# Sparse products of a graph layer: state tables with 2 KB pieces per store, four store buffers, and the product by W moved out of the layer turn

## The edit

The rows of the state tables are laid out partition by partition (row `p * 200 + tile` for place `p` of a tile, before `tile * 128 + p`). A store of four tiles then writes four neighbouring rows, 2 KB, for each partition, where it wrote four pieces of 512 B. `Y` has four buffers instead of two, with a semaphore each. In the turn, the leaky step writes its result into `zt`, two groups ahead of the product; ScalarE copies it to `HTR`; TensorE makes only the product by W+I. The product by W and its bias add are done in the first round of the layer (`k == 0`), group by group, with a second copy by ScalarE (`inner_act`). The number of gathers and their tiles stay.

```diff
-        Y = sb("Y", [P, U, D])
+        Y = sb("Y", [P, RG, D])
...
-        EMPTY = TE + 1
+        EMPTY = (TE + 1) * T
...
+        def rows_of(tab, tile):
+
+            return tab.rearrange("(p t) f -> p t f", t=T)[:, bass.ds(tile, GR), :]
+
         def l1_store(sp, l, k):
             n0 = rounds(l, k + 1)
-            with sp.Fori(0, IT) as i:
-                for h in range(2):
-                    sp.wait_ge(l_ev, 2 * (n0 + i) + h + 1)
-                    sp.dma_start(tab_out(k)[bass.ds((U * i + GR * h) * P, GR * P), :]
-                                 .rearrange("(j p) f -> p j f", p=P), group_of(Y, h)).then_inc(l_tab[h], 16)
+            for i, q in group_loop(sp):
+                sp.wait_ge(l_ev, 2 * n0 + NG * i + q + 1)
+                sp.dma_start(rows_of(tab_out(k), RG * i + GR * q), group_of(Y, q)).then_inc(l_tab[q], 16)
...
+        def two_ahead(eng, one, two):
+
+            for q in range(2):
+                one(0, q)
+            for i, q in group_loop(eng):
+                if not (isinstance(i, int) and i == LI):
+                    one(i + (q + 2) // NG, (q + 2) % NG)
+                two(i, q)
...
         def turn_act(act, l):
...
+            def scaled(i, q):
+                h, f = q % 2, IT * (l - 1) + half(i, q)
+                steady(act, f)
+                act.wait_ge(l_h[h], f)
+                nc.scalar.activation(UR[h][:], zt_of(i, q), ACT.Identity, scale=scol[:, 0:1],
+                                     bias=tcol[:, 0:1]).then_inc(l_u[h], 1)
+
+            def kept(i, q):
+                h, f = q % 2, IT * (l - 1) + half(i, q)
+                steady(act, f + 1, f, IT * (l - 1))
+                act.wait_ge(l_h[h], f + 1)
+                act.wait_ge(l_hz[h], f)
+                act.wait_ge(l_z[h], IT * (l - 1))
+                nc.scalar.copy(HTR[h][:], zt_of(i, q)).then_inc(l_hc[h], 1)
+            two_ahead(act, scaled, kept)
 
         def turn_dve(dve, l):
...
+            def leaky(i, q):
+                h = q % 2
+                dve.wait_ge(l_u[h], IT * (l - 1) + half(i, q) + 1)
+                nc.vector.scalar_tensor_tensor(zt_of(i, q), UR[h][:], 0.01, UR[h][:], ALU.mult,
+                                               ALU.max).then_inc(l_h[h], 1)
+
+            def first_state(i, q):
+                h = q % 2
+                dve.wait_ge(l_hz[h], IT * (l - 1) + half(i, q) + 1)
+                dve.wait_ge(l_tab[q], 16 * (slot_uses(q) * round_no(l, 0) + i))
+                nc.vector.tensor_tensor(group_of(Y, q), PS[:, HZB[h], :, :], wide(bias, P, GR),
+                                        ALU.add).then_inc(l_ev, 1)
+            two_ahead(dve, leaky, first_state)
 
         def turn_pe(pe, l):
...
+            for i, q in group_loop(pe):
+                h = q % 2
+                pe.wait_ge(l_hc[h], 2 * IT * (l - 1) + half(i, q) + 1)
+                pe.wait_ge(l_ev, 2 * rounds(l, 0) + NG * i + q - 1)
+                for j in range(GR):
+                    ins = nc.tensor.matmul(PS[:, HZB[h], j, :], HTR[h][:, j, :], wplus[:], start=True, stop=True)
+                ins.then_inc(l_hz[h], 1)
+
+        def inner_act(act, l):
+            for i, q in group_loop(act):
+                h, n = q % 2, IT * (l - 1) + NG // 2 * i + q // 2
+                steady(act, IT * l, n)
+                act.wait_ge(l_hz[h], IT * l)
+                act.wait_ge(l_z[h], n)
+                nc.scalar.copy(HTR[h][:], zt[:, bass.ds((RG * i + GR * q) * D, GR * D)]
+                               .rearrange("p (s f) -> p s f", f=D)).then_inc(l_hc[h], 1)
...
         def l1_dve(dve, l, k):
...
+                if inner(l, k):
+                    n = IT * (l - 1) + NG // 2 * i + q // 2
+                    dve.wait_ge(l_z[h], n + 1)
+                    nc.vector.tensor_tensor(zt[:, bass.ds(tile * D, GR * D)].rearrange("p (s f) -> p s f", f=D),
+                                            PS[:, ZB_[h], :, :], wide(bias, P, GR), ALU.add).then_inc(l_za[h], 1)
...
         def l1_pe(pe, l, k):
...
+                if inner(l, k):
+                    n = NG // 2 * i + q // 2
+                    pe.wait_ge(l_hc[h], 2 * IT * (l - 1) + IT + n + 1)
+                    pe.wait_ge(l_za[h], IT * (l - 1) + n)
+                    for j in range(GR):
+                        ins = nc.tensor.matmul(PS[:, ZB_[h], j, :], HTR[h][:, j, :], wmat[:], start=True, stop=True)
+                    ins.then_inc(l_z[h], 1)
```

More of the change, by code:

```diff
@@ L624, in _ @@
                 link(dve, "dve", nc.vector.tensor_tensor(qf, qf, has, ALU.add))
-                link(dve, "dve", nc.vector.scalar_tensor_tensor(cum, qf, float(P - TE), cum, ALU.mult, ALU.add))
+                link(dve, "dve", nc.vector.tensor_scalar(cum, cum, float(T), None, ALU.mult))
+                link(dve, "dve", nc.vector.scalar_tensor_tensor(cum, qf, float(1 - TE * T), cum, ALU.mult, ALU.add))
                 link(dve, "dve", nc.vector.tensor_scalar(has, deg[:, 1, :], 0.5, None, ALU.is_gt))
-                link(dve, "dve", nc.vector.tensor_scalar(cum, cum, 1.0 - EMPTY, None, ALU.add))
+                link(dve, "dve", nc.vector.tensor_scalar(cum, cum, float(T - EMPTY), None, ALU.add))
                 link(dve, "dve", nc.vector.tensor_tensor(cum, cum, has, ALU.mult))
                 link(dve, "dve", nc.vector.tensor_scalar(cum, cum, float(EMPTY), None, ALU.add))
-                link(dve, "dve", nc.vector.tensor_tensor(cum[0:1, 0:1], cum[0:1, 0:1], has[0:1, 0:1], ALU.subtract))
-                link(dve, "dve", nc.vector.tensor_scalar(cum[0:1, 0:1], cum[0:1, 0:1], 1.0, None, ALU.add))
+                link(dve, "dve", nc.vector.scalar_tensor_tensor(cum[0:1, 0:1], has[0:1, 0:1], -float(T),
+                                                                cum[0:1, 0:1], ALU.mult, ALU.add))
+                link(dve, "dve", nc.vector.tensor_scalar(cum[0:1, 0:1], cum[0:1, 0:1], float(T), None, ALU.add))
                 nc.vector.tensor_copy(lp_i, cum).then_inc(s_lp, 1)
@@ L862, in build @@
         l_got = pool_sems("l_got", RG)
-        l_tab, l_u, l_h, l_z, l_hz = (sems("l_" + n, 2) for n in "tab u h z hz".split())
+        l_u, l_h, l_hc, l_z, l_za, l_hz = (sems("l_" + n, 2) for n in "u h hc z za hz".split())
+        l_tab = sems("l_tab", NG)
         def tab_in(k):
@@ L870, in tab_out, with round_no, slot_uses, group_loop @@
             return tabs[2] if k < 0 else tabs[k % 2]
+        def round_no(l, k):
+            return l * NL + k - 1
+        def slot_uses(q):
+            return LI + (1 if q < LREM else 0)
+        def group_loop(eng):
+            with eng.Fori(0, LI) as i:
+                for q in range(NG):
+                    yield i, q
+            for q in range(LREM):
+                yield LI, q
         def rounds(l, k):
@@ L880, in zt_group @@
             return zt[:, bass.ds((U * i + GR * h) * D, GR * D)].rearrange("p (s f) -> p s f", f=D)
+        def rows_of(tab, tile):
+            return tab.rearrange("(p t) f -> p t f", t=T)[:, bass.ds(tile, GR), :]
         def l1_store(sp, l, k):
             n0 = rounds(l, k + 1)
-            with sp.Fori(0, IT) as i:
-                for h in range(2):
-                    sp.wait_ge(l_ev, 2 * (n0 + i) + h + 1)
-                    sp.dma_start(tab_out(k)[bass.ds((U * i + GR * h) * P, GR * P), :]
-                                 .rearrange("(j p) f -> p j f", p=P), group_of(Y, h)).then_inc(l_tab[h], 16)
+            for i, q in group_loop(sp):
+                sp.wait_ge(l_ev, 2 * n0 + NG * i + q + 1)
+                sp.dma_start(rows_of(tab_out(k), RG * i + GR * q), group_of(Y, q)).then_inc(l_tab[q], 16)
         def l1_gather(pool, l, k):
             g0 = 2 * rounds(l, k)
-            steady(pool, 16 * rounds(l, k + 1))
-            for h in range(2):
-                pool.wait_ge(l_tab[h], 16 * rounds(l, k + 1))
+            stored = [16 * slot_uses(q) * round_no(l, k + 1) for q in range(NG)]
+            steady(pool, *stored)
+            for q in range(NG):
+                pool.wait_ge(l_tab[q], stored[q])
             for t in range(T):
@@ L906, in build, with half @@
         l_cf, l_ou = sems("l_cf", 2), sems("l_ou", 2)
-        def start_sp(sp):
[L909 to L924, removed]
+        def half(i, q):
+            return NG // 2 * i + q // 2
@@ new lines, in zt_of, with load, store @@
+        def zt_of(i, q):
+            return zt[:, bass.ds((RG * i + GR * q) * D, GR * D)].rearrange("p (s f) -> p s f", f=D)
+        def two_ahead(eng, one, two):
[5 more added lines that the diff above has]
+                two(i, q)
+        def start_sp(sp):
+            def load(i, q):
+                sp.wait_ge(l_ou[q % 2], half(i, q))
+                sp.dma_start(cf[:, q % 2, :], coef_d[:, bass.ds((RG * i + GR * q) * P, GR * P)]).then_inc(l_cf[q % 2], 16)
+            def store(i, q):
+                sp.wait_ge(l_ev, NG * i + q + 1)
+                sp.dma_start(rows_of(tab_out(0), RG * i + GR * q), group_of(Y, q)).then_inc(l_tab[q], 16)
+            two_ahead(sp, load, store)
```

(46 more changed lines are left out.)

## The program it belongs to

```python
def prop(z):
    return segment_sum(edge_weight[:, None] * z[src], dst, num_segments=50000)
for i in range(5):                      # L
    z = h @ W[i] + b[i]
    x_start = prop(z)
    xi = h
    for _ in range(5):                  # RHP
        xi = (prop(xi) + x_start) / 2.9
    mean, var = jnp.mean(xi, axis=0), jnp.var(xi, axis=0)
    out = gamma[i] * (xi - mean) / jnp.sqrt(var + 1e-5) + beta[i]
    h = jnp.where(out > 0, out, 0.01 * out)
```

## The kernel as it stood

| | before |
|---|---|
| median of three runs | 10843.83 us (10836.55 to 10856.17) |
| profiled execution | 10831.8 us, span 10830.0 us |
| PE busy | 7326.6 us (68%) |
| VectorE busy | 6592.3 us (61%) |
| GpSimd busy | 6950.6 us (64%) |
| ScalarE busy | 1226.9 us (11%) |
| gathers, 4800 issues on GpSimd | 4573.5 us busy, mean 953 ns |
| GpSimd idle before a gather, until a store landed | 950.6 us, 24 times |

### Its profile

How to read it: one execution, slowest core, us unless ns; L and a number is a source line. 1 busy time by engine, 2 the same in 40 slices (tenths; PEclk the granted TensorE clock), 3 DMA queues, 4 the chain that set the end, 5 groups by cost and what they waited for, 6 DMA issues and landing times. The chain is left out here.

```text
span 10830.0 us, 166522 instructions
## 1 busy us (share of the span) xinstructions
PE 7326.6 (68%) x38141; PEld 5019.1 (46%) x38141; DVE 6592.3 (61%) x22409; ACT 1226.9 (11%) x2646; POOL 6950.6 (64%) x7094
## 2 busy tenths in 40 slices
PE   4633587797777887778977779777784376650180
PEld 2423554475444674444854447644464265650060
DVE  5654256676666776666766667666667675540276
ACT  0112200001000010000100000100003312440005
POOL 4756257773777737777557777377775576757664
PEclk8755566698666896667976669866677687875555
DMA  3134245533555425555245553355544323651117
GB/s 133 44 110 148 74 93 101 102 58 88 101 100 101 77 72 100 101 100 95 56 100 102 102 101 59 87 101 101 102 76 122 120 66 105 181 139 28 21 32 284
DMA packets 1026345, 1051.83 MB, mean 97 GB/s; under 512 B 190045, under 2 KB 885422, under 8 KB 1026088
## 3 DMA queue, kind: packets, MB, share of 16 engines
q0 software_dynamic: 204800, 382.27, 23.8%
q1 hardware_dynamic: 698344, 512.94, 14.8%
q10 hardware_dynamic: 123072, 155.41, 4.3%
HBM read 552.56 MB, written 509.93 MB: 98 GB/s over the span
## 5 line engine op out<-in xcount | busy, mean ns | idle before, releaser
L901 POOL DMA_INDIRECT G<-tab,gidx x4800 | 4573.5, 953 | 2415.5 <-issue 1354.9
L1059 PE MATMUL PS<-G,lring 128*1 128x128 f32 x9600 | 2105.0, 346 | 1043.4 <-DMA G<-tab,gidx 964.6
L1074 PE MATMUL PS<-G,M 128*128 128x128 f32 x9600 | 2538.9, 393 | 84.8 <-DVE G L394 61.9
L1074 PEld LDWEIGHTS PS<-G,M 128*128 128x128 f32 x9600 | 1911.2, 254 | 700.5 <-DVE G L394 345.8
L394 DVE SCALAR_TENSOR_TENSOR G<-G,whole,PS 1x128 f32<-1x128 f32 (+1 forms) x3900 | 1304.1, 334 | 1462.4 <-PE PS L1059 881.5
L1059 PEld LDWEIGHTS PS<-G,lring 128*1 128x1 f32 x9600 | 594.5, 88 | 2309.0 <-DMA G<-tab,gidx 1907.1
L415 DVE TENSOR_SCALAR M<-keyrow,keycol,wccol 128x128 f32 (+1 forms) x4804 | 1363.4, 357 | 27.4 <-issue 2.0
L1026 DVE TENSOR_TENSOR Y<-PS,big 128x512 f32<-128x512 f32 x950 | 656.9, 691 | 382.6 <-PE PS L1074 369.4
L1035 ACT COPY big<-PS 128x512 f32 x250 | 146.3, 585 | 6155.4 <-PE PS L1070 6155.4
L726 ACT ACTIVATE big<-big,nb,rs 128x128 f32<-128x128 f32 x1564 | 614.8, 480 | 938.8 <-POOL nb L717 915.2
L394 DVE SCALAR_TENSOR_TENSOR carry<-G,whole,PS 1x128 f32<-1x128 f32 (+1 forms) x1300 | 434.5, 334 | 164.7
(11 more groups left out here) (412 smaller groups left out, 10256.7 us busy)
## 6 DMA issues: line engine op xcount, KB each, us to landing
tab<-Y SPq DMA_DIRECT2D x1200, 256.0 KB
G<-tab,gidx POOLq DMA_INDIRECT x4800, 3.4
big<-agg SPq DMA_DIRECT2D x90, 832.0 KB, 6.4
x<-big ACTq DMA_DIRECT2D x60, 832.0 KB, 3.6
big<-x SPq DMA_DIRECT2D x60, 832.0 KB, 4.8
xt_d<-big ACTq DMA_DIRECT2D x30, 858.0 KB, 6.8
x2n<-big ACTq DMA_DIRECT2D x30, 838.5 KB, 3.5
big<-x2n SPq DMA_DIRECT2D x30, 838.5 KB, 5.1
```

Source lines behind the costliest of these rows:

```text
L901: pool.indirect_dma_start(G[:, t % RG, 0:D], None, tab_in(k), bass.IndirectOffsetOnAxis(ap=gidx[:, t:t + 1], axis=0)).then_inc(l_got[t % R ...
L1059: nc.tensor.matmul(PS[0:1, CAR, j, :], lring[:, GR * h + j:GR * h + j + 1], G[:, s, 0:D], start=True, stop=True).then_inc(l_row, 1)
L1074: ins = nc.tensor.matmul(PS[:, SUM + h, j, :], M[:, GR * h + j, :], G[:, s, 0:D], start=True, stop=True)
```

## A guess before measuring

The prediction took GpSimd's gathers to bound the rounds, and a chain of waits between engines the turns, with GpSimd idle until stores land. Sum: 10844 - 200 + 20 - 15, about 10650 us, range 10590 to 10760 us.

## On the chip

| | before | after |
|---|---|---|
| median | 10844.11 us (10836.55 to 10856.17) | 10615.64 us (10608.96 to 10619.52) |
| profiled span | 10830.0 us | 10604.9 us |
| TensorE busy | 7326.6 us | 7193.1 us |
| VectorE busy | 6592.3 us | 6562.4 us |
| ScalarE busy | 1226.9 us | 1458.8 us |

The account below looks back on a forecast made before the run.

Parts of the forecast that it names:

- A pair of groups takes about 3.2 us, set by ScalarE, and a turn saves 50 us.: In the turns between layers: a pair falls from 5.22 to about 3.2 us, saving 200 us in four turns.
- The moved product costs 5 us in each first round.: In each layer's first round: nearly all of the added work hides behind the gathers, costing 20 us in all.
- Stores of 2 KB pieces land 0.7 us sooner at each round end, 15 us in all.: At round ends: larger store pieces land a little sooner, an estimated 0.7 us each, giving 15 us back.
- The stores might hold the turn at its old pace.: Rival, turns: stores no faster, added VectorE work costs 138 us in first rounds, about 10980 us; chance of slower 0.05.

## Review

### Why the prediction was right

The main cause: the turn between layers, 25 pairs of groups without gathers, became shorter. A pair takes 2.88 us instead of 5.22, because it holds less work and its engines wait far less for each other. From the last gather of a layer to the first of the next GpSimd stood 152.8 us before and 94.4 us after in the first turn; over the four turns 605.4 and 375.8 us. That is 229.6 us, and the median fell by 228. What made the turn shorter, by the sum over four turns in one profiled execution each (the new order works two groups ahead; old stores are 512 B pieces and two buffers):

| turn | four turns | saved |
|---|---|---|
| before | 605.4 us | |
| old order and old stores, product by W left out | 435.1 us | 170.3 us |
| new order and new stores, product by W in the turn | 456.5 us | 148.9 us |
| new order and old stores, product moved | 413.5 us | 191.9 us |
| after | 375.8 us | 229.6 us |

Neither taking the product out nor the new order is enough alone, and their gains don't add up to the whole, because each lifts a different limit. The old turn was a chain: VectorE waited for TensorE and TensorE for VectorE in every pair of groups, 5.22 us with six operations of VectorE. Without the product the same chain is shorter, 3.43 us. Working two groups ahead with the product still there removes the chain, and then VectorE and TensorE are both busy for 60.00 of 60 us, with six operations of VectorE in 3.57 us. With both, a pair has four operations of VectorE and four of ScalarE and takes 2.88 us. With the old stores the new order added only 21.6 us once the product was out (435.1 to 413.5), and the new stores the last 37.7. No run has the new order with the product still in the turn and the old stores.

**A pair of groups takes about 3.2 us, set by ScalarE, and a turn saves 50 us.** That working ahead hides most of the chain was right, and the size a little off: 2.88 us, and 57 us a turn. The term took ScalarE's copy at the 0.80 us of its scaling, but the copy took 0.60 us. That ScalarE sets the pair is not shown. ScalarE and VectorE are busy for 53.73 and 53.53 of 60 us, about 2.6 us a pair each, and both still wait a little; the same 60 us (2480 to 2540 us) in the kernel after show it (waits: us in total, times, longest):

```profile
DVE Y L1013 <- PE PS L1023: 5.4, 20, 0.5
ACT UT L990 <- DVE big L1006: 4.2, 19, 0.5
...
ACT UO L990 <- DVE big L1006: 1.2, 5, 0.4
```

So the two engines are nearly full together, and short waits for each other and for TensorE fill the last 0.3 us.

**The moved product costs 5 us in each first round.** It cost nothing that shows: the first rounds of layers 1 to 4 took 251.3 us on average after and 251.2 before. The argument held that a layer's last round carries a second wide operation of VectorE and GpSimd still keeps its full pace there. The gathers come every 1.25 us, which is 5 us for the four tiles of a group, and the work on a group still fits under that.

**Stores of 2 KB pieces land 0.7 us sooner at each round end, 15 us in all.** The direction was right, but the size was a guess with no row behind it, and the gaps at the 19 other round ends show no gain: 9.19 us before, 9.30 after, and 9.35 with 512 B pieces put back into the kernel after. Two things cancel there. The end of the first round of layer 1, with the last add into `Y` and the next gather (start, us, instruction, idle before it), in the kernel before, the kernel after, and the kernel after with 512 B pieces:

```profile
2865.07 0.69 DVE L1026 TENSOR_TENSOR Y<-PS,big 128x512 f32<-128x512 f32 x1 [0.55 <-PE PS L1074]
...
2869.02 0.95 POOL L901 DMA_INDIRECT G<-tab,gidx  x1 [9.42 <-DMA tab<-Y]
```

```profile
2808.27 0.69 DVE L1070 TENSOR_TENSOR Y<-PS,big 128x512 f32<-128x512 f32 x1
...
2811.84 0.95 POOL L923 DMA_INDIRECT G<-tab,gidx  x1 [8.66 <-issue]
```

```profile
2806.93 0.69 DVE L1068 TENSOR_TENSOR Y<-PS,big 128x512 f32<-128x512 f32 x1
...
2810.79 0.95 POOL L921 DMA_INDIRECT G<-tab,gidx  x1 [9.16 <-issue]
```

From the end of the last add to the next gather are 3.26 us before, 2.88 after and 3.17 with 512 B pieces; over all 19 ends the means are 3.26, 2.88 and 3.16 us, and none lies more than 0.03 us off its mean. So a store did free the next round 0.38 us sooner, 0.28 us of it by the larger pieces, about half of the term. But the stretch ahead of it, from the last gather to the last add, grew from 5.93 to 6.43 us on average and used that up. The moved product isn't the reason, since the stretch is 6.44 us with the product put back into the turn; the reason is not shown.

Of the 2.88 us the packets of a store fill about 0.66, by their share in a turn (46.5% of 65 us for 46 stores), against 0.83 in pieces of 512 B. When the store itself lands can be read where the kernel after was given the waits of two buffers (KB each, median us from issue to landing, for the last store of the same round):

```profile
tab<-Y SPq DMA_DIRECT2D x1, 256.0 KB, 2.0
```

The Trainium skill, "DMA: Bandwidth & Descriptors", section "Anatomy of one DMA — SWDGE (gpsimd) path", gives a DMA a fixed part of about 2.0 us, most of it the confirmation of the write. It describes another queue than the one that stores here, and this trace shows less: 2.0 - 0.66, about 1.3 us, beside the packets.

**The stores might hold the turn at its old pace.** They didn't, but they were nearer to it than the forecast's sum supposed. With both old properties of the stores put back, a pair in the new turn waited 0.6 to 0.7 us for a store and took 3.27 us, and the kernel took 10653.36 us. Either property alone left the time where it was within the intervals (10609.14 us with 512 B pieces, 10616.08 us with the waits of two buffers). So about 38 of the 230 us in the turns need at least one of the new store properties; the sum had given the stores 15 us, and at the round ends.

The forecast's closeness is in part luck: the misses of 20 us for the moved product and 15 us for the stores nearly cancel. The gain of the turns was 30 us above its term, and the time came out 34 us below the forecast.

### What to carry to other kernels

When two engines pass work to and fro in a short loop, count both the operations of every busy engine and the waits in the chain: here taking the product out and working ahead lifted different limits, and either one alone left another standing. Work moved out of a loop can be free where it lands if that stage is paced by something else, as here by the gathers; another stage of the same pace that already carries such a load was good evidence for it in the profile before. Bigger store pieces and more store buffers stood in for each other in the turns (4.6 and 14.8 us when undone alone, 37.7 together), so undo such parts together before calling them useless. And a mean gap that stays the same can hide a gain: split it at the last instruction that the wait depends on.

### What the runs showed of the hardware that was not expected

The first rounds took the extra product with hardly more busy time on TensorE. From the first gather of that round to its last, in the kernel before, in the kernel after, and in the kernel after with the product by W put back into the turn (stretch and length, then busy us and instructions of TensorE, its weight loads, VectorE, ScalarE and GpSimd, then granted clock, DMA share, GB/s):

```profile
2607.30:2859.60 252.30, 199.55 (x783) 104.00 (x784) 164.70 (x534) 0.00 (x0) 191.65 (x200) 0.66 0.56 102
```

```profile
2551.40:2803.20 251.80, 205.09 (x1173) 133.06 (x1174) 192.75 (x583) 29.03 (x47) 191.12 (x200) 0.95 0.54 102
```

```profile
2570.50:2822.40 251.90, 199.88 (x785) 105.38 (x786) 163.37 (x534) 0.00 (x0) 191.22 (x200) 0.66 0.53 102
```

There are 1173 matmul records instead of 783, and the busy time is 205 instead of 200 us. The granted clock was 0.95 of the upper level of 2.4 GHz on average instead of 0.66, a mean between stretches at 2.4 and at 1.2 GHz; without the product it is 0.66 again, so the rise goes with the product and with no other part of the change. The masked product, which is the same in all three, shows it: 332 ns a record after, 421 before, 422 with the product back in the turn. The added matmuls were busy for 58 us, and the masked product and the carried sums became 45 us shorter (205.4 to 160.6 us). Nothing of that is in the time: the round takes 251.8 us with the product and 251.9 without it.

Pieces of 512 B cost the DMA engines little here: 0.83 us a store against 0.66 us for the same 256 KB in pieces of 2 KB, and 0.28 us at the end of a round.
